# A graph-attention and mixture layer on one core: the attention stage rebuilt

**Profiler page.** One profiled execution on the slowest core, in us unless ns is written; L12 is line 12 of the kernel. 1 busy time (PEld: TensorE's weight loads), 2 busy tenths in 40 slices (PEclk: granted clock), 3 DMA queues, 4 the chain that ended last, 5 costly groups with the idle time before them and its releaser, 6 DMA issues. The chain is left out here.

```text
span 1230.9 us, 29597 instructions
## 1 busy us (share of the span) xinstructions
PE 1106.4 (90%) x9709; PEld 883.6 (72%) x9709; DVE 966.6 (79%) x2218; ACT 733.9 (60%) x1713; POOL 678.5 (55%) x663
## 2 busy tenths in 40 slices
PE   5999999999499999989999899627999999999992
PEld 4776776776377767666676677517999998998992
DVE  5999999999479898889989997734766776876863
ACT  4566565565387566656666666314666666666662
POOL 4888888888376677676776767430032231232233
PEclk8999999999699999999999999957999999999997
DMA  3222222221411111111111114113132332332200
GB/s 114 79 75 73 76 76 73 76 71 40 58 32 36 37 43 44 36 43 42 43 43 39 40 42 123 44 45 122 46 87 65 94 96 66 95 95 73 68 16 16
DMA packets 70324, 76.37 MB, mean 62 GB/s; under 512 B 29998, under 2 KB 59439, under 8 KB 70134
## 3 DMA queue, kind: packets, MB, share of 16 engines
q1 hardware_dynamic: 42784, 55.50, 15.1%
q0 software_dynamic: 26896, 19.11, 6.6%
q10 hardware_dynamic: 576, 0.90, 0.3%
HBM read 42.22 MB, written 35.80 MB: 63 GB/s over the span
## 5 line engine op out<-in xcount | busy, mean ns | idle before, releaser
L867 ACT ACTIVATE sq<-p_sel 128x500 f32<-128x500 f32 (+1 forms) x425 | 225.6, 578 | 84.4 <-PE p_sel L946 83.0
L1342 POOL DMA_INDIRECT out<-res,token x64 | 98.6, 1540 | 305.5 <-DVE res L1515 271.3
L334 POOL TENSOR_TENSOR feat<-qk_ext 125x544 f32<-125x544 f32 x150 | 178.8, 1222 | 7.2 <-ACT qk_ext L364 6.7
L946 PE MATMUL p_sel<-q_hlT,sel 128*128 128x250 f32 x800 | 176.1, 323 | 5.6 <-ACT sq L867 5.5
L1460 DVE TENSOR_TENSOR h_lo<-h,h_hi 128x492 fp32r<-128x492 f32 x128 | 84.9, 667 | 99.1 <-ACT h_hi L1368 98.6
L946 PEld LDWEIGHTS p_sel<-q_hlT,sel 128*128 128x128 f32 x800 | 122.7, 193 | 48.9 <-ACT sq L867 31.8
L1439 PE MATMUL p_o<-w_hi,h_hi 128*123 128x256 f32 x512 | 146.0, 285 | 0.9 <-DVE h_lo L1460 0.8
L1439 PE MATMUL p_o<-w_hi,h_lo 128*123 128x256 f32 x512 | 143.8, 281 | 0.0
L1439 PE MATMUL p_o<-w_lo,h_hi 128*123 128x256 f32 x512 | 143.7, 281 | 0.0
L1364 ACT ACTIVATE h<-p_h,b_now 128x492 f32<-128x492 f32 x128 | 85.1, 665 | 76.8 <-PE p_h L1416 69.5
L534 DVE TENSOR_TENSOR feat<-p_k,qk_ext 125x2176 f32<-125x2176 f32 x50 | 121.2, 2424 | 9.0 <-issue 6.9
(11 more groups left out here) (220 smaller groups left out, 2935.6 us busy)
## 6 DMA issues: line engine op xcount, KB each, us to landing
q_all<-in_w SPq DMA_DIRECT2D x16, 1024.0 KB, 9.7
slots<-blank SPq DMA_DIRECT2D x24, 334.4 KB
slot_rows<-slots SPq DMA_DIRECT2D x16, 501.6 KB
table<-t_st SPq DMA_DIRECT2D x50, 127.0 KB
x_all<-in_x SPq DMA_DIRECT2D x50, 125.0 KB
out<-row SPq DMA_DIRECT2D x25, 250.0 KB
out<-res,token POOLq DMA_INDIRECT x64, 5.2
q_all<-in_b SPq DMA_DIRECT2D x1, 984.0 KB
```

The lines of the kernel that those rows point to most:

```text
L334: pool.tensor_tensor(products(u, h, h + 1), held_k(u, h, h + 1), shifted_k(u, h, h + 1), ALU.mult).then_inc(s_kkp, 1)
L867: act.activation(o, p_sel[k % 3][:, 0:n], ACT.Square).then_inc(s_sqd, 1)
L946: mm = pe.matmul(bank[:, c * NP:(c + 1) * NP], sel[:, (head % 2) * CH + ch, :], q_hlT[:, p, head // 2, :], start=True, stop=True)
L1342: pool.indirect_dma_start(out, bass.IndirectOffsetOnAxis(ap=token[:, (2 * p + b - 2) % 4, i:i + 1], axis=0), res[:, b, i, :], None, bounds ...
```

**Timings so far.**

| what | value |
|---|---|
| time, median of 3 runs (lowest to highest) | 1233.45 us (1227.94 to 1236.71) |
| profiled execution: its time, its span | 1232.67 us, 1230.9 us |
| granted TensorE clock, mean | 0.959 of full speed |
| TensorE busy | 1106.4 us (90%) |
| VectorE busy | 966.6 us (79%) |
| ScalarE busy | 733.9 us (60%) |
| GpSimd busy | 678.5 us (55%) |

**Task.**

```python
# graph term
tmp = jnp.einsum('nh,nhd->nd', alpha[:n], xt[col[:n]])
out = jnp.broadcast_to(tmp[:, None, :], (n, heads, out_ch))
# attention
kv_mod = jnp.einsum('bhni,bhnj,bhne->bhije', kn, kn, vN)
kv = jnp.einsum('bhnd,bhne->bhde', kn, vN)
y = A * jnp.einsum('bhni,bhnj,bhije->bhne', qn, qn, kv_mod) + scale ** 2 * Bc * jnp.einsum('bhnd,bhde->bhne', qn, kv) + scale ** 4 * Cc * vsum
y_norm, y = (y[..., :1], y[..., 1:])
y = y / y_norm
# whole layer
xn = _layernorm(x, axis=-1)
x = x + gnn(xn, edge_index, ...) + mix(xn[None], ...)[0]
x = x + ffn(_layernorm(x, axis=-1)[None], ...)[0]
```

**Change tried.** All in `build_b`. The denominators are formed with rows on partitions: `gram_rows` writes the weighted queries of 125 rows, VectorE multiplies by q, sums each head, adds N, takes 16 reciprocals a row, and spreads them; `spread_rec` transposes them and ScalarE copies them to `rec_T`. The former column-wise product, its high and low parts, and the division of 128x250 tiles are gone. A selection matmul uses 64 array rows, one head on each half; the two heads write two banks, and one square covers 1000 columns of both. Two double banks replace three single ones. GpSimd no longer forms the low part of the product nor adds the graph term to x; VectorE adds it, after two half sums instead of one strided sum. The pipeline is one step shorter, and the orders on all engines are rearranged: GpSimd's addition of the projection's bias comes one step earlier. `ones64` is kept from the stage before. The core of the diff:

```diff
-        p_sel = [ps(f"p_sel{i}") for i in range(3)]
+        p_sel = [ps("p_sel0", 2), ps("p_sel1", 2)]
         p_y = [ps("p_y0"), ps("p_y1")]
-        p_gram, p_tr, p_proj = ps("p_gram"), ps("p_tr"), ps("p_proj")
+        p_tr, p_dp = ps("p_tr"), ps("p_dp")
 
...
+        ORDER = (0, 1, 2, 3, None, 4, 5, 6, 7)
...
+        def unit(k):
+
+            g, h = k // 4, k // 2 % 2
+            return g, h, 2 * g + k % 2, 2 * (k % 2)
...
+                    if inside(j - 4, PAIR_N):
+                        pool.wait_ge(s_slot, j - 3)
+                        pool.wait_ge(s_gt, j - 3)
                         pool.sem_inc(b_met[0], 1)
                         for u in range(2):
                             pool.indirect_dma_start(
                                 slots, bass.IndirectOffsetOnAxis(ap=slot[:, 1 - p, u:u + 1], axis=0),
-                                row[:, (r - 5) % 4, u, :], None, bounds_check=E * SLOTS - 1,
-                                oob_is_err=False).then_inc(s_scat[(r - 5) % 4], 16)
-                    if inside(j, TILES // 2):
+                                row[:, (r - 4) % 4, u, :], None, bounds_check=E * SLOTS - 1,
+                                oob_is_err=False).then_inc(s_scat[(r - 4) % 4], 16)
+                    if inside(j, PAIR_N):
                         pool.wait_ge(s_gp, j + 1)
-                        wait(pool, s_tmp, j)
+                        wait(pool, s_tmp, 2 * j)
                         pool.tensor_tensor(prod[:], rows[:, p, :, 0:D].rearrange("p t (h d) -> p t h d", h=GH),
                                            gp[:].unsqueeze(3).to_broadcast([PT, 2, GH, GD]), ALU.mult).then_inc(s_prod, 1)
-                        pool.wait_ge(s_wh, j + 1)
-                        wait(pool, s_yn[1], j)
-                        pool.tensor_tensor(w_lo[:], w_t[:], w_hi[:].bitcast(F32), ALU.subtract).then_inc(s_wl, 1)
...
-                        x4 = xj.rearrange("p t (r d) -> p t r d", r=GH)
-                        pool.tensor_tensor(x4, x4, tmp[:, p, :, :].unsqueeze(2).to_broadcast([PT, 2, GH, GD]),
-                                           ALU.add).then_inc(s_gadd, 1)
...
+                        g, h, b, r = unit(k)
+                        act.activation(sq[:, g, r:r + 2, 2 * h:2 * h + 2, :].rearrange("p r c n -> p r (c n)"),
+                                       bank[:].rearrange("p (r n) -> p r n", r=2)[:, :, 0:2 * NP],
+                                       ACT.Square).then_inc(s_sqd, 1)
...
+                    if i == 4:
+                        pe.wait_ge(s_evh, 2 * j + 2)
+                    wait(pe, s_sqd, j * FILLS + i - 1)
+                    bank, k = p_sel[(p + i) % 2], ORDER[i]
+                    if k is None:
                         for b in range(H // 2):
                             mm = pe.matmul(bank[:, 0:NP], sel[:, 8 + b, :], q_hlT[:, p, b, :], start=b == 0,
                                            stop=b == H // 2 - 1)
                     else:
-                        g, f = k // 9, k % 9
-                        head = R * g + f % 4
+                        g, h, b, r = unit(k)
                         for c in range(2):
-                            ch = 2 * (f // 4) + c
-                            mm = pe.matmul(bank[:, c * NP:(c + 1) * NP], sel[:, (head % 2) * CH + ch, :],
-                                           q_hlT[:, p, head // 2, :], start=True, stop=True)
+                            for hp in range(2):
+                                rows_ = slice(64 * hp, 64 * hp + 64)
+                                mm = pe.matmul(bank[:, 512 * hp + c * NP:512 * hp + (c + 1) * NP],
+                                               sel[rows_, hp * CH + 2 * h + c, :], q_hlT[rows_, p, b, :],
...
+                def contract(j, d):
+
+                    g, h = d // 2, d % 2
+                    pe.wait_ge(s_sqd, j * FILLS + (2, 4, 7, 9)[d])
+                    if d == 0:
+                        wait(pe, s_y[0], j)
+                    for c in (2 * h, 2 * h + 1):
+                        for r in range(R):
+                            q = slice(HD * r, HD * r + HD)
+                            mm = pe.matmul(p_y[g][q, 0:NP], coef[:, g, c, q], sq[:, g, r, c, :],
+                                           start=g == 0 and c == 0, stop=g == 1 and c == CH - 1, skip_group_check=True)
+                    if d == 3:
+                        mm.then_inc(s_yd[1], 1)
+
+                def far(j, p):
+
+                    pe.wait_ge(s_sqd, j * FILLS + 5)
+                    wait(pe, s_y[1], j)
+                    for g in (1, 0):
+                        half_ = slice(64 * g, 64 * g + 64)
+                        mm = pe.matmul(p_y[g][:, 0:NP], coef5[half_, g, :], sq5[half_, p, :], start=g == 1, stop=g == 0,
+                                       skip_group_check=True)
+                    mm.then_inc(s_yd[0], 1)
+
+                def linear(g, p):
+
+                    pe.matmul(p_y[g][:, 0:NP], lin[:, g, :], q_fT[:, p, g, :], start=False, stop=False,
...
+                def gram_rows(j, p):
+
+                    pe.wait_ge(s_evf, j + 1)
+                    wait(pe, s_x2, j - 1)
+                    for u in range(2):
+                        pe.matmul(p_dp[0:PT, u * D:(u + 1) * D], ones64[:], s_two[:], start=True, stop=False,
+                                  skip_group_check=True)
+                        for g in range(G):
+                            mm = pe.matmul(p_dp[0:PT, u * D + g * 128:u * D + (g + 1) * 128],
+                                           q_fT[:, p, g, u * PT:(u + 1) * PT], gram[:, g, :], start=False, stop=True,
+                                           skip_group_check=True)
+                    mm.then_inc(s_gram, 1)
+
+                def spread_rec(j):
+
+                    pe.wait_ge(s_rec, j + 1)
+                    for g in range(G):
+                        for u in range(2):
+                            mm = pe.transpose(p_dp[:, g * NP + u * PT:g * NP + (u + 1) * PT],
+                                              rec_w[:, u * H + R * g:u * H + R * g + R, :].rearrange("p h d -> p (h d)"),
+                                              ident[0:PT, 0:PT])
+                    mm.then_inc(s_recT, 1)
 
                 def turn_hl(j, p, i):
 
...
-                    dve.wait_ge(s_yn[g], j + 1)
-                    wait(dve, s_proj, j)
-                    dve.tensor_scalar(y_t[:, g, :], p_y[g][:, NP:2 * NP], float(N), None, ALU.add).then_inc(s_den[g], 1)
-                    dve.wait_ge(s_den[g], j + 1)
-                    dve.reciprocal(y_t[:, g, :], y_t[:, g, :]).then_inc(s_rden[g], 1)
-                    dve.wait_ge(s_rden[g], j + 1)
+                    dve.wait_ge(s_yd[g], j + 1)
+                    dve.wait_ge(s_recE, j + 1)
+                    wait(dve, s_proj, j - 1)
                     c = 132 + 18 * g + ND
-                    dve.scalar_tensor_tensor(out=y_t[:, g, :], in0=p_y[g][:, 0:NP], scalar=sums[:, c:c + 1],
-                                             in1=y_t[:, g, :], op0=ALU.add, op1=ALU.mult).then_inc(s_y[g], 1)
+                    dve.scalar_tensor_tensor(out=y_t[:, p, g, :], in0=p_y[g][:, 0:NP], scalar=sums[:, c:c + 1],
+                                             in1=rec_T[:, p, g, :], op0=ALU.add, op1=ALU.mult).then_inc(s_y[g], 1)
 
                 def step(j, r, div):
...
+                        dve.wait_ge(s_gram, j + 1)
+                        wait(dve, s_recT, j)
+                        dve.tensor_tensor(qg[:], p_dp[0:PT, :].rearrange("p (h d) -> p h d", d=HD),
+                                          q_st[:, p, :].rearrange("p (h d) -> p h d", d=HD), ALU.mult).then_inc(s_qg, 1)
+                        dve.wait_ge(s_qg, j + 1)
+                        dve.tensor_reduce(den[:], qg[:], AX_X, ALU.add).then_inc(s_red, 1)
+                        dve.wait_ge(s_red, j + 1)
+                        dve.tensor_scalar(den[:], den[:], float(N), None, ALU.add).then_inc(s_den, 1)
+                        dve.wait_ge(s_den, 2 * j + 1)
+                        dve.reciprocal(rec[:], den[:]).then_inc(s_den, 1)
+                        dve.wait_ge(s_den, 2 * j + 2)
+                        dve.tensor_copy(rec_w[:], rec[:].unsqueeze(2).to_broadcast([PT, 2 * H, HD])).then_inc(s_rec, 1)
+                    if inside(j - 4, PAIR_N):
...
+                        dve.reciprocal(row[:, (r - 3) % 4, :, GATE], rsum[:]).then_inc(s_gt, 1)
+                    if inside(j, PAIR_N):
+                        dve.wait_ge(s_ge, j + 1)
+                        dve.tensor_reduce(gsum[:], ge[:], AX_X, ALU.add).then_inc(s_share, 1)
+                        dve.wait_ge(s_share, 2 * j + 1)
+                        dve.reciprocal(grec[:], gsum[:]).then_inc(s_share, 1)
+                        dve.wait_ge(s_share, 2 * j + 2)
+                        wait(dve, s_prod, j)
+                        dve.tensor_tensor(gp[:], ge[:], grec[:].unsqueeze(2).to_broadcast([PT, 2, GH]),
```

(183 more changed lines are left out.)

424 lines of the change are left out of this document (138 added, 286 removed).

**Forecast.** The prediction took VectorE and GpSimd, going round together, to bound the attention step at about 16.3 us. 25 x 2.5 = 62 us less, with start losses and shorter drain cancelling, gave 1172 us, range 1140 to 1206.

**Effect.** The edit saved 4.7% of the run time.

The kernel after takes 1174.01 us (median of 4 runs, 1172.03 to 1174.94), the kernel before 1233.24 us beside it: ratio 0.9527, 95% interval 0.9502 to 0.9552. The spans of the profiled executions are 1171.6 and 1230.9 us.

The account below looks back on a forecast made before the run.

Parts of the forecast that it names:

- forecast step of 16.3 us: Attention stage: one step (two tiles) falls from 18.84 to about 16.3 us, 25 x 2.5 = 62 us less.
- The end of the stage: Shorter drain at the attention stage's end, taken to cancel the small losses at its start; no separate size given.
- VectorE's reciprocals: Attention step: VectorE loses two reciprocals of 1716 ns, 3.4 us a step.
- other relief of VectorE: Attention step: 2.8 us of other wide VectorE passes go (adding N, weighting by q, strided sum); most of a wait too.
- Its new load: VectorE in the attention step: about 11.5 to 12.5 us needed, from about 17.1, including about 3.5 us of new work.
- The wait on the 8-column subtraction: VectorE's 3.32 us there end with GpSimd's second 512-column sum; the first moves to VectorE, so most should go.
- The round of VectorE and GpSimd: Scatters follow the late gate reciprocal, the graph product follows them; VectorE waits about 2 us at each step's end.
- 2.5 to 3 us off TensorE: Attention step: selection matmuls paired on half the array save 2.5 to 3 us of about 17.4, leaving some 14.
- The feared case: Halves do not overlap, TensorE and ScalarE take turns: step about 19.5 us, kernel about 1252; slower by over 1%: 0.05.

**Why the prediction held, and where its reasons did not.**

**The size.** Forecast 1172 us (1140 to 1206), measured 1174.01. The forecast step of 16.3 us was 16.10 us; 25 steps lost 62.9 us where 62 were forecast. That these agree so closely is partly luck: the forecast started from one step of 18.84 us, and 25 x (18.84 - 16.10) would be 68.5 us. From the first graph product of the stage to the last a step takes 18.4 us on average before and 15.9 after, because the first steps are shorter than the steady ones in both. The end of the stage gave 2.5 us back, which the forecast took to cancel.

**The main cause.** GpSimd, more than VectorE's arithmetic, set the pace of the step, and the change takes two passes out of the list of instructions that GpSimd works through each step: the low part of the product (500 columns, 1.28 us) and the addition of the graph term to x (512 columns, 1.29 us). Before, the step of 18.84 us was GpSimd's list of about 15.8 us and 3.0 us of waits in it, for VectorE's graph weights `gp`, ScalarE's high part of the product and VectorE's norm statistics (0.81 + 0.43 + 1.76):

```profile
613.70 1.04 POOL L816 TENSOR_TENSOR prod<-rows,gp 125x512 f32<-125x512 f32 x1 [0.81 <-DVE gp L1192]
615.16 1.28 POOL L820 TENSOR_TENSOR w_lo_b<-w_t,w_hi_b 128x500 fp32r<-128x500 f32 x1 [0.43 <-ACT w_hi_b L899]
618.21 0.19 POOL L823 TENSOR_TENSOR ve<-row,eps 125x2 f32<-125x2 f32 x1 [1.76 <-DVE row L1222]
```

After, the same count gives a list of about 13.3 us and 2.8 us of waits: 1.10 for `gp`, 0.24 behind the product, and about 1.5 before the scatters, which start 1.07 us after VectorE's routing has written their slots (578.54 us). Three measurements show that GpSimd's list is part of the limit: the kernel after with two passes of 1.04 us put back on GpSimd alone took 1218.06 us, 44 of the 59 us; the kernel before with the two passes cut to a few columns took 1204.22 instead of 1230.32 us, though VectorE and TensorE kept all their work; and with the contraction shortened, cutting GpSimd's addition of the projection's bias ("bias sum" below) took the kernel after from 1170.40 to 1153.89 us.

From the side of the kernel before, the two passes are 26 of the 59 us. For the rest the traces show a link that the forecast did not have: VectorE's sum into a row buffer must wait until the scatter out of that buffer, issued by GpSimd in the same step, has landed, and the norm statistics for which GpSimd waits come behind this sum. With the two passes cut it waited for that in 19 of the 25 steps (0.74 us at 617 us); in the kernel after it waits for no transfer. That the reordering is worth the rest is read from these traces; no run undid it alone. A small part is TensorE's clock: four times in the stage of the kernel before the granted clock fell to its lower level (0.5 of full speed, 1.2 GHz) for 3.4 us, once behind a stretch in which TensorE had stood idle for 1.42 us, and the four steps there took 20.0 to 20.3 us, where all but one of the other steady ones took 18.4 to 18.9; in one of the four VectorE waited 1.49 us for TensorE's `p_y`, and GpSimd 2.18 instead of 0.81 us for `gp`. In the kernel after it stays at 1.00 from 336.5 to 735.5 us. By these steps I estimate 4 x 1.5 = 6 of the 59 us.

**VectorE's reciprocals.** The forecast booked 3.4 us a step of reciprocals, among other relief of VectorE, as the source of the gain. Its new load was sized well (11.5 to 12.5 us forecast, 74.35% of 16.1 = 12.0 measured), but the source is wrong: taking the two reciprocals out of the kernel before left it at 1231.41 us, ratio 0.9992 (0.9979 to 1.0005). VectorE was waiting for GpSimd: a hold of 3.3 us, in which one of its small instructions does not end before a sum of GpSimd does, moved from one small instruction to another, and its sum into the row buffer waited for the landing of GpSimd's scatters. The relief matters as room for the shorter step: with 3.44 us put back, the kernel after took 1189.34 us.

**The wait on the 8-column subtraction.** The forecast saw a subtraction on 8 columns of VectorE last 3.32 us in the kernel before. It was read rightly as a wait that ends with GpSimd's bias sum, and most of it went: what is left is a hold of about 0.5 us on the addition of N to the denominators. The forecast took it as idle room in VectorE; in the kernel after it is the link of the round that sets the step, from GpSimd's bias sum over VectorE's order up to `gp` and back to GpSimd's graph product.

**The round of VectorE and GpSimd.** The forecast had a round of these two engines, with the scatters behind the gate reciprocal and VectorE waiting about 2 us for the graph product behind the scatters. It was right in kind and wrong in its links. The scatters do not wait for the gate reciprocal of the same step: they start (579.61 us) before it (582.77), and the product waits 1.10 us for `gp` after them. VectorE's half sums of the product start without waiting for it. With the product moved ahead of the scatters the kernel therefore did not gain: it took 1202.46 us, because the scatters then delayed the bias sum, which held VectorE 2.14 us.

**TensorE.** Here a size was off. The forecast took 2.5 to 3 us off TensorE and left 14; its stream is about 16.06 us (15.20 us measured with 0.86 us of it left out and GpSimd's bias sum cut), just under the round. Of the kernel before, TensorE was busy 95.75 of 100 us in steps of about 17.5 us when GpSimd's passes were cut, so at most about 16.8 us a step: the stream lost at most some 0.7 us. Four half-array matmuls take 0.43 us, where two on the full array took 0.34 in the kernel before, and the full-array matmuls beside them slow down. Sharing the array between two heads was worth 10.7 us (1184.71 us without it). The feared case, halves that do not overlap, did not come: four on halves take 0.43 us from start to start, four on the full array 0.64. (Its step of 19.5 us would have made 1250 us, 25 x 0.66 more, and not 1252.)

So the number was right in part by luck: two near limits, GpSimd with VectorE at 16.1 us and TensorE just below, lay where one wrongly built round had been forecast.

**What to carry to other kernels.**

When an instruction of a few columns is recorded as lasting microseconds, look which instruction on another engine ends at the same time, and follow that engine's whole list round the step: here VectorE, busy 90.67 of 100 us in the kernel before, was in part only waiting. Before booking an engine's saved time as gain, ask where its wait will move to; a run that removes only that work answers it. An engine at 100% is no proof that it sets the step alone: TensorE was busy 99.98 of 100 us in the kernel after, and 0.86 us less of its work a step left the step at 16.08 us instead of 16.10, because another round lay just above its stream.

**What the runs showed of the hardware.**

A GpSimd sum over two tiles holds VectorE's small SBUF instructions until it ends: an addition over 125x16 elements took 0.175 us at its shortest, 0.65 beside the bias sum, 3.15 with a second sum ahead of that one; reductions and instructions that read PSUM were not held in these rows (the 1.09 us sum `tmp` ran on beside GpSimd's subtraction in the kernel before). The longest hold began 0.8 us before the first sum, while a gather was being issued (565.80 against 566.62 us). An issue by itself need not hold: in the kernel before with GpSimd's two passes cut, a subtraction over 125x8 elements that began 0.42 us into a gather's issue (609.41 against 608.99 us) took 0.18 us. Why the long hold begins ahead of the sum stays open. The Trainium skill, "SBUF — State Buffer", Terms, in its entry on the shared port pair, says that VectorE and GpSimd contend for one pair of ports and that the loser "fully blocks"; the ends of these holds agree.

Changing between half and full array costs TensorE time: a unit of four selection matmuls on halves takes 0.33 us when another half-array matmul follows, 0.43 otherwise, and a projection (four matmuls on the full array) in front of one 1.06 us instead of 0.78. The Trainium skill, "TensorEngine Tiling (Array Packing)", Key Properties, says that a change of tiling mode drains TensorE; the longer neighbours are in line with that. Together they gave back most of what the halves saved: the eight units of a step take 3.3 us instead of 4.9, about 40 us in 25 steps, and 10.7 us were kept.
